# Last expert stored by quarters, and identity matmuls between the expert stage and the second layer

**Profiler page.** The page is one execution under the profiler, slowest core; times in us unless marked ns, Lnnn a source line. Parts: engine busy times, 40 slices in busy tenths (PEclk is TensorE's granted clock), DMA queues, the critical chain, the costliest instruction groups (busy, mean ns, idle before and its releaser), DMA issues. The chain is left out here.

```text
span 877.7 us, 18209 instructions
## 1 busy us (share of the span) xinstructions
PE 796.1 (91%) x6116; PEld 695.0 (79%) x6116; DVE 604.8 (69%) x1470; ACT 462.4 (53%) x1001; POOL 461.9 (53%) x498
## 2 busy tenths in 40 slices
PE   6889999999999999999999786867889999838997
PEld 5678888888888888888898675767778888737996
DVE  4677677776676776767676645864488889506996
ACT  4465665555566555555655534530355555405663
POOL 0365556556555654655655633422136777524665
PEclk9999999999999999999999986985799999967999
DMA  6401112102111110110110007100334455426652
GB/s 220 133 1 61 35 39 72 50 14 72 48 33 50 60 59 12 60 59 15 57 37 25 14 25 272 53 12 25 129 118 121 131 139 131 55 30 186 200 180 96
DMA packets 51933, 68.57 MB, mean 78 GB/s; under 512 B 8752, under 2 KB 46120, under 8 KB 50728
## 3 DMA queue, kind: packets, MB, share of 16 engines
q1 hardware_dynamic: 45735, 59.51, 21.0%
q0 software_dynamic: 6144, 8.39, 5.4%
HBM read 51.11 MB, written 16.78 MB: 77 GB/s over the span
## 5 line engine op out<-in xcount | busy, mean ns | idle before, releaser
L635 POOL TENSOR_TENSOR a_prob<-a_prob,a_negmax 128x480 f32<-128x480 f32 x128 | 123.7, 988 | 203.1 <-DVE a_negmax L806 203.1
L578 ACT ACTIVATE a_prob<-a_prob,a_rstd_b 128x240 f32<-128x240 f32 x256 | 112.9, 490 | 81.9 <-POOL a_prob L635 80.3
L643 POOL TENSOR_TENSOR a_prob<-a_prob,a_rden 128x480 f32<-128x480 f32 x128 | 123.8, 989 | 1.6 <-DVE a_rden L816 1.6
L677 DVE TENSOR_TENSOR a_otl<-ap_pv,a_oth 128x512 fp32r<-128x512 f32 x64 | 44.2, 691 | 111.2 <-ACT a_oth L569 111.2
L797 DVE TENSOR_TENSOR a_prob<-ap_sim,a_bias 128x480 f32<-128x480 f32 x128 | 77.6, 647 | 6.2 <-PE ap_sim L432 6.2
L432 PEld LDWEIGHTS ap_sim<-a_kt,a_qt 64*128 64x128 f32 x1024 | 62.1, 187 | 23.8 <-issue 22.7
L338 PE MATMUL ap_job<-a_xth,a_wqhi 128*128 128x256 f32 x256 | 77.3, 302 | 2.8 <-ACT a_v L539 1.7
L445 PE MATMUL ap_t<-ident,a_prob 128*120 128x128 f32 x512 | 69.6, 278 | 9.4 <-POOL a_prob L643 9.4
L806 DVE TENSOR_REDUCE a_negmax<-a_prob 128x4 f32<-128x480 f32 x128 | 76.8, 641 | 0.0
L814 DVE TENSOR_REDUCE a_den<-a_prob 128x8 f32<-128x960 f32 x64 | 73.1, 1142 | 1.9 <-POOL a_prob L643 1.9
L432 PE MATMUL ap_sim<-a_kt,a_qt 64*128 64x120 f32 x1024 | 73.9, 284 | 0.0
(11 more groups left out here) (300 smaller groups left out, 2265.9 us busy)
## 6 DMA issues: line engine op xcount, KB each, us to landing
expert_raw<-in_we SPq DMA_DIRECT2D x8, 1536.0 KB, 7.4
a_xt<-in_xt SPq DMA_DIRECT2D x16, 256.0 KB, 3.4
a_xin<-in_x SPq DMA_DIRECT2D x16, 256.0 KB, 4.1
a_xres<-in_x SPq DMA_DIRECT2D x16, 256.0 KB, 2.8
x<-a_x SPq DMA_DIRECT2D x16, 256.0 KB, 4.0
xn<-a_xn SPq DMA_DIRECT2D x16, 256.0 KB, 2.2
l_x<-x SPq DMA_DIRECT2D x16, 256.0 KB, 3.2
l_xr<-x SPq DMA_DIRECT2D x16, 256.0 KB, 2.7
```

Source lines behind the costliest of these rows:

```text
L578: last = nc.scalar.activation(ap, ap, ACT.Exp, scale=rstd_x[b.par][:, t:t + 1])
L635: nc.gpsimd.tensor_tensor(ap, ap, negmax[g % 2][:, odd, :].unsqueeze(2).to_broadcast([P, TT * 2, J]), ALU.add).then_inc(shifted, 1)
L643: nc.gpsimd.tensor_tensor(ap, ap, rden[g % 2][:, odd, :].unsqueeze(2).to_broadcast([P, TT * 2, J]), ALU.mult).then_inc(normed, 1)
```

**Timings so far.**

| what | value |
|---|---|
| device time, median of 3 | 878.63 us |
| profiled execution: device time, span | 879.54 us, 877.7 us |
| busy in the span: PE, DVE, ACT, POOL | 796.1, 604.8, 462.4, 461.9 us |
| granted PE clock over the span | 0.947 of full speed |

**Computes.**

```python
# first layer, expert part (8 experts, 512 tokens each)
scores = (x_flat @ Wg.T).T
top_vals, token_idx = jax.lax.top_k(scores, capacity)
token_w = jax.nn.softmax(top_vals, axis=-1)
xg = x_flat[token_idx]
h = silu(einsum('eic,ehc->eih', xg, W1)) * einsum('eic,ehc->eih', xg, W3)
y = einsum('eih,ech->eic', h, W2) * token_w[..., None]
out = zeros_like(x_flat).at[token_idx.reshape(-1)].add(y.reshape(-1, c))
# x = x + out; then the second layer, a batch of 256 tokens at a time
x = x + attention(layernorm(x), ctx, ...)
x = x + tanh(layernorm(x) @ W @ A1 @ A2 + bias)
```

**Change tried.** The last expert's four output quarters go to four PSUM banks: the two output banks and two that its hidden layer has left. PE signals after each quarter, ScalarE weighs and signals each quarter, and GpSimd waits for each quarter. After the last `down` PE multiplies the f32 identity by a weight tile of 512 f32 columns 12 times, into banks that nothing reads afterwards; in the second layer's block it does the like 3 times before its loop.

```diff
+        quarters = (y_ps[0], u_ps[0], y_ps[1], g_ps[0])
...
                 for q in range(QT):
-                    if q % 2 == 0:
+                    if e == E - 1:
+                        pool.wait_ge(y_done, 2 * e + q + 1)
+                    elif q % 2 == 0:
                         pool.wait_ge(y_done, 2 * e + q // 2 + 1)
                     pool.indirect_dma_start(...)
...
-                        last = mm3(y_ps[q // 2][:, (q % 2) * D:(q % 2 + 1) * D], (hh[c][:, m, rows], hl[c][:, m, rows]),
+                        out_ap = quarters[q][:, 0:D] if isinstance(e, int) and e == E - 1 else y_ps[q // 2][:, (q % 2) * D:(q % 2 + 1) * D]
+                        last = mm3(out_ap, (hh[c][:, m, rows], hl[c][:, m, rows]),
                                    (down_h[c][:, cols], down_l[c][:, cols]), m == 0, m == HT - 1)
-                    if q % 2:
+                    if q % 2 or isinstance(e, int) and e == E - 1:
                         last.then_inc(y_made, 1)
...
             expert_loop(pe, body)
             down(E - 1, 1)
+            pe.wait_ge(t_hi, 2 * E)
+            pe.wait_ge(t_lo, 2 * E)
+            for n in range(12):
+                nc.tensor.matmul(t_ps[n % 2][:, :], ident[:, :], wg[:, 0:2, :].rearrange("p e c -> p (e c)"), start=True, stop=True)
...
+                if isinstance(e, int) and e == E - 1:
+                    for q in range(QT):
+                        act.wait_ge(y_made, 2 * e + (q + 1))
+                        nc.scalar.mul(y[c][:, q, :], quarters[q][:, 0:D], weight[c][:, q:q + 1]).then_inc(y_done, 1)
+                    return
...
+            for n in range(3):
+                nc.tensor.matmul(pv_ps[:, :], ident[:, :], ffn_w[:, :, :].rearrange("p k c -> p (k c)"), start=True, stop=True)
             loop(pe, body, LAGS)
```

**Outcome.** New time over old: 0.9953, so close to no change.

The kernel after takes 873.06 us (median of 20 runs, 869.83 to 876.69), the kernel before 877.35 us in the same comparison (20 runs): ratio 0.9953, 95% interval 0.9936 to 0.9969. The ratio leaves out one slow run of the kernel before, of 1017.11 us. By the ratio the change saves 4.1 us of 877 (2.7 to 5.6); the forecast, 874.2 against 878.63, was 4.4.

A forecast was written before the change was run, and what follows sets the result against it. Not PE but the path of the last expert's four scatters, their landing, the block's end and the second layer's first loads bounds the changed stretch. Quarters 1.9 plus clock 3 save 4.9 us at best; likeliest 874.2 us, range 871.3 to 877.0.

The forecast's parts named there:

- That the clock falls after PE stops: Between the last expert and the second layer: PE's clock falls about 3 us after PE stops, still 0.50 in 795 to 800.
- the clock term: Second layer's start: identity matmuls keep PE's clock up, shrinking about 9 us of half-clock work by 4.5, taken as 3 us.
- The twelve were put at 10.3 us: After the last down: twelve identity matmuls, about 0.86 us each, run from 774.6 to 785, before the block's end near 786.2.
- the three at 2.6: Second layer's block, before its loop: three identity matmuls fill 2.6 us while the first load is under way.
- The fear that the clock falls again in the gaps of the first batches: Second layer's first batches: the clock may still fall in their gaps, so the likeliest time was set at 874.2 us.
- the quarters' term: Last expert's outputs: first scatter starts near 771.4 instead of 773.35, moving the whole chain and first load by 1.9 us.

**Why the prediction was right, and which term was mis-sized.**

The main cause of the 4.1 us is PE's clock at the start of the second layer, which the identity matmuls hold up. Without the identity matmuls, or with the twelve alone, the second layer took 88.8 to 89.6 us from its first load to the end, its first batches at a granted clock of 0.50 (eight score instructions 2.06 us). With PE kept at work, but for 0.33 to 1.78 us, until the first rows came it took 86.0 to 86.5 (1.15 us): 2.3 to 3.6 us. With the three alone taken out of the change the stretch went from 86.5 back to 88.9. The smaller part is the quarters: 1.2 to 2.0 us between the last hidden block and the second layer's first load. The two make 3.5 to 5.6, and the ratio of the whole change says 2.7 to 5.6. These parts are read from one trace of each kernel. Whole times do not part them: with fifteen identity matmuls, the three, and the outputs in pairs the kernel took 873.77 us against 876.36 (ratio 0.9935 to 0.9980), much like the whole change.

- The forecast was 1.9 us from the quarters and 3 us from the clock, 4.9 at best and 4.4 as likeliest; 4.1 was measured.
- That the clock falls after PE stops and leaves the first batches slow, and that matmuls whose results nobody reads prevent it, was right. The Trainium skill (TensorE: Matmul & The Clock Gate, "What's actually happening") says of this clock that "the default state is throttled, and activity releases the throttle". The traces agree: in the kernel without the twelve the clock was at 0.50 for all but the first 3 us of PE's 12 us of stand-still, and at 1.00 again by the end of the three that followed.
- The size of the clock term, 3 us, lay inside the measured 2.3 to 3.6. That is luck in part: it was cut down from 4.5 us for waits that no row priced. The twelve were put at 10.3 us and took 10.46, the three at 2.6 and took 2.81; they were not on the path, since fourth scatter to first load was 9.11 us after and 9.15 before.
- The fear that the clock falls again in the gaps of the first batches, for which the forecast was set above the sum, did not come true: in every kernel with the three it was 1.00 from the first scores on. What was kept back for it and what the quarters fell short by at full clock offset each other, so the total is closer than its terms.
- The step that missed is the quarters' term: that the first scatter can start after the first quarter instead of the first pair, 1.9 us sooner, and the whole chain with it. This held where the last down (the last expert's output matmuls) began at a granted clock of 0.50, as in the trace it was read from: from the last hidden block to the second layer's first load 21.2 and 21.1 us by pairs, 19.2 by quarters, 1.9 to 2.0 us. Where it began at full clock the pairs took 19.7 us and the quarters 18.5, only 1.2. There the twelve matmuls of the first quarter were done sooner, in the trace of the whole change at 766.07, but the token weights only at 766.70, and the first weighing began at 766.74, its wait ended by VectorE's last step on the weights. I had priced PE at one clock and not asked when the weights were ready. What the weights cost was not measured by taking that wait away: the run that computed them earlier began at 0.50, where PE ended the wait whatever the weights did.
- What it left out is that the two halves help each other. With twelve and three identity matmuls but the outputs in pairs, PE stood still for 2.96 us between the blocks, the clock fell, the three took 4.51 us, and the second layer took 87.2 us; by quarters it stood still for 1.78 and the second layer took 86.5. With fifteen instead of twelve and the outputs in pairs it stood still for 0.33 us, the three took 2.81 and the second layer 86.0. These are one trace each.

The two profiled spans, 877.7 and 868.7 us, overstate the change: 3.2 us of their 9.0 lie ahead of the last expert's end, in code that is the same in both, and the last expert's output matmuls began at a granted clock of 0.50 in the one and of 1.00 in the other.

**What to carry to other kernels.**

Where PE must wait at a stage's end for stores and loads, look at the granted clock of the next stage's first batches: if it is at its lower level and PE bounds that stage, matmuls that nobody reads can hold it. Here the twelve ended before the release and cost the path nothing. They were worth nothing in the second layer without a second group behind the block's end: 88.9 us with the twelve alone, 88.8 with neither, 87.7 with the three alone, 86.0 to 86.5 with both where PE stood still for at most 1.78 us between them. Ask also what the wait holds: in the kernel before some 5 us of it passed with no engine busy and no data moving. And price a shorter chain with the engine's clock at both levels, since with the faster one another input may come last.

**What had not been expected of the hardware.**

- The same stand-still of PE ahead of the last expert's output matmuls, 2.44 us, cost the clock in some executions and not in others: of eight traces four began these matmuls at 0.50 and four at 1.00, with the same code there. The Trainium skill (TensorE: Matmul & The Clock Gate, "What's actually happening") says that the count of slow matmuls of one kernel differs from run to run; the traces agree. It moves the time from the last hidden block to the second layer's first load by 1.5 us by pairs (19.7 to 21.2) and by 0.7 by quarters (18.5 to 19.2).
- The three brought the clock back sooner than the second layer's first batches did. In the kernel without the twelve the three began at the lower level, took 5.09 us, and the clock was full at their end; in the kernel before, the first batches began at 791.0 and the clock was at 0.50 until after 801, about 10.5 us. With the quarters alone it came back after about 8.7 us, and with the twelve but not the three after about 8.9 (estimates from the mean clock of 2 us windows), which goes with a second layer of 88.8 and 88.9 us instead of 89.6. So even the three alone, which delayed the first batch by about 2.1 us, gave a shorter second layer (87.7 us against 88.8).
